# Residual sums kept in DRAM through the expert stage, and expert results numbered by graph, node, choice

## What was changed

Each group's residual sum is copied from `x1` to a DRAM tensor `x1_d` in the attention stage, by the SP queue, after the loads of x. In the expert stage the ACT queue brings it back into `x1` in 16 chunks, now with a graph on each partition and its nodes along the free axis. The number that a node's results carry is changed from (node, graph, choice) to (graph, node, choice), so the last stage reads `y_d` with a graph on each partition too, and the output store follows the same order. DVE waits once, before the last stage, for the 16 chunks.

```diff
--- before.py
+++ after.py
@@ -57,6 +57,7 @@
 
         rows_d = nc.dram_tensor("rows_d", [E * CAP + TP, ROW], I32).ap()
         y_d = nc.dram_tensor("y_d", [PAIRS, D], F32).ap()
+        x1_d = nc.dram_tensor("x1_d", [B, N, D], F32).ap()
 
         ps = ctx.enter_context(nc.psum_tensor("ps", [128, 8, 512], F32))
 
@@ -236,6 +237,8 @@
         s_hid_lo = sem("s_hid_lo")
         s_down_ps = sem("s_down_ps")
         s_yw = sem("s_yw")
+        s_x1_out = sem("s_x1_out")
+        s_x1_back = sem("s_x1_back")
         s_c_half = sem("s_c_half")
         s_c_sum = sem("s_c_sum")
         s_stored = sem("s_stored")
@@ -383,6 +386,11 @@
             with sp.Fori(4, B // CB) as i:
                 load_x(i)
 
+            x1_rows = x1_d.rearrange("b n d -> n b d")
+            with sp.Fori(0, NG) as g:
+                sp.wait_ge(s_x1, g + 1)
+                sp.dma_start(x1_rows[:, of(g), :], x1[:, of(g), :]).then_inc(s_x1_out, 16)
+
 
             sp.wait_ge(s_tab, 1)
             no_pair = pad[:, :].rearrange("p (c r) -> p c r", c=1).to_broadcast([128, TP // 128, ROW])
@@ -421,7 +429,7 @@
 
             for q in range(YB):
                 sp.wait_ge(s_y_out[q], 16 * TC * ((NT - q + YB - 1) // YB))
-            yv = y_d.rearrange("(n b k) d -> n b (k d)", n=N, k=2)
+            yv = y_d.rearrange("(b n k) d -> b n (k d)", n=N, k=2)
 
             def load_y(c, q):
                 sp.dma_start(y_in(q), yv[:, bass.ds(c * CB, CB), :]).then_inc(s_y_in[q], 16)
@@ -443,7 +451,7 @@
             pool.memset(pad[:, 0:D], 0).then_inc(s_const, 1)
             pool.memset(pad[:, D:D + 1].bitcast(F32), PAIRS + 1.0).then_inc(s_const, 1)
             pool.memset(pad[:, D + 1:ROW], 0).then_inc(s_const, 1)
-            pool.iota(ids[:, :], pattern=[[2, B]], base=1, channel_multiplier=2 * B).then_inc(s_const, 1)
+            pool.iota(ids[:, :], pattern=[[2 * N, B]], base=1, channel_multiplier=2).then_inc(s_const, 1)
             pool.iota(iota_i[:, 0:E], pattern=[[-1, E]], base=E, channel_multiplier=0).then_inc(s_const, 1)
             pool.iota(iota_i[:, E:2 * E], pattern=[[CAP, E]], base=0, channel_multiplier=0).then_inc(s_const, 1)
             pool.iota(iota_i[:, 2 * E:], pattern=[[1, NT]], base=0, channel_multiplier=0).then_inc(s_const, 1)
@@ -559,7 +567,16 @@
             act.wait_ge(s_tab, 1)
             act.activation(egap[:, 0:1], egap[:, 0:1], ACT.Gelu)
 
+            act.wait_ge(s_x1_out, 16 * NG)
+            act.wait_ge(s_xn, NG)
+
+            def x1_back(i):
+                v = bass.ds(i * CB, CB)
+                act.dma_start(x1[:, v, :], x1_d[:, v, :]).then_inc(s_x1_back, 16)
+
             def slot_b(s, k):
+                if k == 0 and not isinstance(s, int):
+                    x1_back((s - FIRST_B) // RB)
                 t, q = s + 1, (k + 1) % 2
                 if tile(t):
                     e = act.value_load(tabs[0:1, bass.ds(t + NT, 1)], min_val=0, max_val=E - 1)
@@ -585,11 +602,10 @@
                     last.then_inc(s_yw, 1)
             phase_b(act, slot_b)
 
-            ov = out.rearrange("b n d -> n b d")
             with act.Fori(0, B // CB) as i:
                 act.wait_ge(s_c_sum, i + 1)
                 v = bass.ds(i * CB, CB)
-                act.dma_start(ov[:, v, :], x1[:, v, :]).then_inc(s_stored, 16)
+                act.dma_start(out[:, v, :], x1[:, v, :]).then_inc(s_stored, 16)
 
 
         @block.vector
@@ -914,6 +930,7 @@
                                           ALU.subtract).then_inc(s_hid_lo, 1)
             phase_b(dve, slot_b)
 
+            dve.wait_ge(s_x1_back, 16 * (B // CB))
             with dve.Fori(0, B // CB // YB) as i:
                 for q in range(YB):
                     v = bass.ds(i * YB * CB + q * CB, CB)
```

## What the kernel has to compute

```python
def reference(x, adj, ...):
    x = x + gnn(layernorm(x), adj, W, a)          # per graph: softmax over masked neighbours, then elu
    x = x + ffn(layernorm(x), Wr, br, ...)
    return x

def ffn(x, ...):                                   # x as 16384 nodes x 128
    top_p, top_idx = top_k(softmax(xt @ Wr + br), 2)
    weights = top_p / top_p.sum(-1)
    xn = (xt - mu) * rsqrt(var + eps)
    h = gelu((xn * ln_g[e] + ln_b[e]) @ W1[e] + b1[e])    # 128 -> 512, for each chosen expert e
    y = h @ W2[e] + b2[e]                                 # 512 -> 128
    return (weights[:, :, None] * sel).sum(axis=1)        # sel: y of the two chosen experts
```

## Where the time went without the edit

| | |
|---|---|
| time, median of 3 runs | 957.55 us (956.14 to 960.44) |
| time of the profiled execution | 959.47 us |
| its span | 956.9 us |
| PE busy | 694.9 us (73%) |
| DVE busy | 703.2 us (73%) |
| ACT busy | 523.9 us (55%) |
| GpSimd busy | 588.2 us (61%) |
| expert stage (about 460 to 886 us): PE busy in 540 to 880 us | 329.7 of 340 us |
| last stage, 890 to 957 us: PE, ACT, GpSimd busy | 0 us |

### Profiler output for the unedited kernel

How to read it: one execution, slowest core, us unless ns; L and a number is a source line. 1 busy time by engine, 2 the same in 40 slices (tenths; PEclk the granted TensorE clock), 3 DMA queues, 4 the chain that set the end, 5 groups by cost and what they waited for, 6 DMA issues and landing times.

```text
span 956.9 us, 23190 instructions
## 1 busy us (share of the span) xinstructions
PE 694.9 (73%) x6066; PEld 508.0 (53%) x6067; DVE 703.2 (73%) x2408; ACT 523.9 (55%) x1308; POOL 588.2 (61%) x560
## 2 busy tenths in 40 slices
PE   2877777676866677410899999999999999995000
PEld 1666666565655566310566666666666666664000
DVE  5499988787879788960677777777777777773690
ACT  1587766666666667310566666666666666663000
POOL 0003777666576667775277777777777777777000
PEclk9998888787789789655899999999999999998555
DMA  3314531111111111117454434433444444441899
GB/s 106 99 46 143 170 92 49 49 43 49 37 52 46 49 43 52 51 54 156 70 96 87 84 81 89 89 81 82 89 89 85 92 87 96 82 89 31 354 412 287
DMA packets 176094, 94.24 MB, mean 98 GB/s; under 512 B 122981, under 2 KB 164764, under 8 KB 173992
## 3 DMA queue, kind: packets, MB, share of 16 engines
q1 hardware_dynamic: 142120, 51.17, 22.9%
q0 software_dynamic: 17280, 34.13, 11.1%
q10 hardware_dynamic: 16640, 8.39, 3.1%
HBM read 30.11 MB, written 46.74 MB: 80 GB/s over the span
## 4 chain that ended last, share of the span: by engine, by line
issue 31%; POOL 22%; DVE 13%; PE 12%; ACT 12%; DMA 4%; ACTq 1%; POOLq 1%; SPq 0%; DVEq 0%
POOL y_d L474 20%; ACT arena L546 4%; PE ps L1007 3%; ACT arena L535 3%; PE ps L941 3%; POOL rows_d L464 3%; DMA w2h<-y_d 2%; ACT arena L489 2%; PE ps L962 2%; PE ps L964 1%; DVE x L806 1%; DVE arena L743 1%; DVE nmx L749 1%; DVE st L637 1%; DVE x L921 1%
## 5 line engine op out<-in xcount | busy, mean ns | idle before, releaser
L474 POOL DMA_INDIRECT y_d<-yw,y_idx x284 | 328.6, 1157 | 108.4 <-issue 87.4
L464 POOL DMA_INDIRECT rows_d<-row_out,idx x256 | 257.2, 1005 | 188.4 <-issue 105.5
L572 ACT ACTIVATE arena<-ps,b1c 128x512 f32<-128x512 f32 x284 | 179.9, 684 | 53.6 <-PE ps L1053 46.3
L911 DVE CAST arena<-arena 128x1024 f16<-128x1024 f32 x142 | 106.2, 748 | 97.5 <-ACT arena L572 97.5
L913 DVE TENSOR_TENSOR arena<-arena 128x1024 f16<-128x1024 f32 x142 | 174.0, 1226 | 4.9
L1068 PE MATMUL ps<-w2h,arena 128*128 x2272 | 173.9, 219 | 0.0
L583 ACT ACTIVATE yw<-ps,w_sel 128x128 f32<-128x128 f32 x284 | 81.2, 369 | 133.1 <-PE ps L1068 133.1
L1068 PEld LDWEIGHTS ps<-w2h,arena 128*128 128x128 f16 x2272 | 136.0, 98 | 16.1 <-issue 16.1
L1051 PE MATMUL ps<-rT,w1h 128*128 128x512 f16 x284 | 109.0, 384 | 43.5 <-DMA rT<-rows_d 35.1
L941 PE MATMUL ps<-ident,arena 128*128 128x128 f32 x384 | 74.6, 327 | 62.3 <-ACT arena L546 28.9
L1068 PE MATMUL ps<-w2l,arena 128*128 x1136 | 109.8, 219 | 0.0
(11 more groups left out here) (171 smaller groups left out, 1105.8 us busy)
## 6 DMA issues: line engine op xcount, KB each, us to landing
x<-in_x_dram SPq DMA_DIRECT2D x16, 512.0 KB
out_dram<-x ACTq DMA_DIRECT2D x16, 512.0 KB, 6.2
y_d<-yw,y_idx POOLq DMA_INDIRECT x284
w_stage<-in_L_ffn_W_dram SPq DMA_DIRECT2D x16, 256.0 KB, 2.7
rows_d<-row_out,idx POOLq DMA_INDIRECT x256, 2.4
w1h<-y_d SPq DMA_DIRECT2D x4, 1024.0 KB, 7.7
w1l<-y_d SPq DMA_DIRECT2D x4, 1024.0 KB, 7.8
w2h<-y_d SPq DMA_DIRECT2D x4, 1024.0 KB, 7.8
```

Of the source, the lines that this page charges most:

```text
L464: pool.indirect_dma_start(rows_d[:, :], bass.IndirectOffsetOnAxis(ap=idx[:, kg, n:n + 1], axis=0), row_out[:, kg, n % GB, :], None).then_i ...
L474: pool.indirect_dma_start(y_d[:, :], bass.IndirectOffsetOnAxis(ap=y_idx[:, k, c:c + 1], axis=0), yw[:, k % YB, c, :], None, bounds_check=P ...
L572: last = act.activation(hid(q)[:, c, :], ps_up[:, c, :], ACT.Gelu, bias=b1c[:, bass.ds(e * HC + c, 1)], scale=1.0 / WS)
L911: dve.tensor_copy(hid_h(q)[:, v, :], hid(q)[:, v, :]).then_inc(s_hid_hi, 1)
```

## Timing with the edit

Change in run time: +1.4%.

The changed kernel takes 972.57 us (median of four runs, 967.92 to 973.63) against 958.51 us for the kernel before (956.14 to 960.44): a ratio of 1.0141, 95% interval 1.0106 to 1.0176. It is 1.4% slower, where 1% faster was forecast. The profiled execution is the fastest of the four, with a span of 966.0 us against the 956.9 us of the profile before, so the profiles show 9.1 of the some 14 us.

What follows compares the result with a forecast made beforehand. The prediction took the last stage to be bound by DMA before and after: 957.5 us, minus 10 for larger store pieces, plus 1 for added traffic and issues, gives 948.5, stated as 948 us, range 940 to 954.

Steps and rivals of the forecast that it cites:

- the charge for the 16 issues: Expert stage: 16 more transfers issued by ScalarE, idle over a third of the time; 1 us allowed, together with added traffic.
- The rival that was named: Attention: outgoing copies delay row scatters by 0.4 us a group, 32 groups cost 13 us, to 960 us; slower had chance 0.06.
- The traffic: 8.4 MB out in attention at DMA share 0.14, 8.4 MB back at 0.41; neither fills the engines.
- The gain in the last stage: Last stage, DMA-bound before and after: stores in 4 KB instead of 512-byte pieces save about 10 us.
- that term: Last stage's stores: DMA time falls from 29.7 us in 512-byte pieces to 19.3 us in 4 KB pieces.
- The 435 GB/s that the sum assumed for the stores: Last stage: rate taken from 16.8 MB of results read in 38.6 us, applied to the 4 KB stores, giving 19.3 us.

Runs made afterwards that it cites:

- the run without the way back: The changed kernel without the 16 transfers that bring the residual sums back in the expert stage: 951.68 us, 0.9925 of the kernel before.

## Review

### Why the prediction was wrong

**Main cause of the slowdown.** The 16 transfers that bring the residual sums back are issued from ScalarE's queue just ahead of a tile's Gelu activations, one in every fourth tile. This changes the moments at which GpSimd's scatters of results meet VectorE's subtractions (of 128x1024, two to a tile) in the expert stage. GpSimd was at its limit there already, so it became the engine that sets the pace: the scatters took 434.1 instead of 416.0 us from the first to the last. With everything else of the change kept, moving the issue to the SP queue gave 414.4 us and a kernel of 953.9 us; moving it behind the Gelu activations on ScalarE gave 415.1 us and 953.58 us; leaving the issue in its place and cutting each transfer from 512 KB to 4 KB gave 433.6 us and 971.54 us, against 972.57 us for the whole change. So the misplaced issue costs 19 us, and the rest of the change gains 5 us on the 958.51 us of the kernel before.

**The step that failed: the charge for the 16 issues.** The prediction reasoned that ScalarE issues 16 more transfers in a stage where it is idle over a third of the time, and allowed 1 us for these and the copies out together. It also said that no compute waits directly on the added transfers, which holds for their data but not for their issue. The idle share was right and answered the wrong question. Most of ScalarE's idle time lies behind the Gelu activations (1.84 us of waiting for matmuls in each tile). Ahead of them, where the issue was put, there was a gap of 0.74 us in every fourth tile, and the issue with the rest of ScalarE's queue work did not quite fit into it: the gap became 0.85 us. And the engine to ask about was GpSimd. The prediction looked at its attention work and not at its expert work, though the page showed it: 284 scatters of 1157 ns and the 0.31 us between them make 5.86 us a tile, where a tile lasted 5.87 us. With nothing left over, the 0.07 us by which the mean scatter grew (1157 to 1225 ns) went into the time 284 times, 19 us in all.

**How a small delay becomes 18 us.** A later Gelu by 0.11 us, 16 times, is 2 us and not 18. The rest is made between GpSimd and VectorE. In both kernels a scatter that starts while VectorE subtracts takes 1.55 to 1.69 us instead of 0.98, unless only the last 0.11 us of the subtraction are left (none started with a time between 0.11 and 0.69 us left); a cast holds it up in the same way (0.21 us left: 1.06 us). In the kernel before, mostly one scatter in four met the subtraction and the pattern repeated tile after tile: 69 of 284 scatters over 1.5 us, and the scatters of a tile began 2.0 to 2.4 us after ScalarE's last result for it, from tile 8 to tile 69 of 0 to 70. After the change it is 97, up to three in a tile, and GpSimd falls behind: this distance is 2.1 us at tile 8, 4.8 us at tile 16 and 8.0 us at tile 22. From tile 16 on VectorE, which may fill a buffer of row numbers only when the scatters of four tiles earlier have landed, waits for that in 34 tiles, 51.0 us in total; before, it never did. The tiles with such a wait last 6.41 us on the mean, the others from tile 4 on 5.79 us. That the delay of ScalarE costs nothing by itself was seen by taking a quarter of the scatters away in both kernels: the stage took 411.3 us without and 410.7 us with the 16 issues (one run of each). How exactly the later activations keep the pattern from settling, event by event, was not followed.

By the Trainium skill (SBUF — State Buffer, Who interferes with whom), VectorE and GpSimd share one read and one write port under an exclusive lock; an instruction of VectorE with two inputs in SBUF contends with a GpSimd instruction that reads SBUF, and which of the two has to wait is decided by who issued first. The traces agree: each of the 166 scatters of over 1.5 us in the two kernels, which take their row numbers from SBUF, starts within a subtraction whose two inputs lie in SBUF, and ends about 0.85 us after it. That the ports are the reason was not tested by a run.

**The rival that was named was the wrong one.** The strongest way to a slower kernel was said to be a delay of the row scatters in attention by the copies of the sums out to DRAM, to 960 us. That stage shows no loss: its 256 scatters took 257.2 us of GpSimd's time before and after, and the expert scatters began at 469.7 us before and 467.3 us after.

**The traffic was judged rightly.** 8.4 MB out during attention and 8.4 MB back during the expert stage were said to hurt nothing. With all of it kept and only the issuing queue changed, the kernel is 0.5% faster than before.

**The gain in the last stage was there, but smaller: 6.2 us of 10.** The prediction had the stage limited by DMA, with stores in 512-byte pieces costing 29.7 us and stores in 4 KB pieces 19.3 us. In the run without the way back, the store queue shows 2.2% of 948.9 us = 20.9 us. Summed over the packets of the traces instead of the page's rounded shares it is 29.2 and 20.5 us: that term saved 8.7 us, not 10.4. Of the other 2.5 us, 2.2 are time that the engines did not use, as the stage's DMA share was 0.97 over its 63.3 us and no longer 1.00; the loads of results took 40.6 us of the engines, 40.4 before. The 435 GB/s that the sum assumed for the stores was read off the loads, in a stretch that begins at 890 us. But the loads begin at 887.4 us, and they took 40.4 us of the engines instead of the 38.6 us of the sum, which is 415 GB/s. The bytes of the whole stage went at 398 GB/s on the mean (362 before), and at 422 GB/s from 907 to 960 us, where the share was full.

By the Trainium skill (DMA: Bandwidth & Descriptors, Where 436 GB/s comes from) about 435 GB/s is the most that the ports between the DMA engines and SBUF carry. The 422 GB/s measured over loads and stores together lie 3% below it.

**Without the misplaced issue** the rest of the change is worth what is left of the forecast: 953.58 and 953.9 us in two forms that do all the work, 0.5% faster than the kernel before and inside the range that was given (940 to 954 us), though at its very end.

### What to carry to other kernels

An engine's idle share says little about what an added instruction costs; look for the idle time right ahead of the place where it is put, and for what follows it. If scatters issued by GpSimd take about as long as a whole tile, GpSimd is a second bottleneck even though its busy share reads 61%: add the gap between scatters before comparing (5.86 us against 5.87 us here). And when two engines get in each other's way, count the long instances of an instruction in both traces, since a change elsewhere can move how often they meet.

### What was not expected of the hardware

- A GpSimd scatter of 128 rows takes 0.98 us when undisturbed and 1.55 to 1.69 us when it starts within a VectorE subtraction of 128x1024 that has 0.69 to 0.83 us left; it ends 0.85 us after the subtraction. With 0.11 us left or less it takes 0.98 us. The long form happened to a quarter of the scatters in the kernel before already.
- The time of the expert scatters fell into two groups, with nothing between them: 414.4, 414.9, 415.1 and 416.0 us in four kernels without an issue ahead of the Gelu activations, 433.6 and 434.1 us in the two with it and with all scatters.
- An issue that moves 4 KB costs the kernel as much at this place as one that moves 512 KB (971.54 and 972.57 us), and ScalarE's queue more: 0.59 us against 0.36 us.
- Stores from SBUF in 4 KB pieces took 20.5 us of the DMA engines for 8.39 MB (409 GB/s), in 512-byte pieces 29.2 us (287 GB/s).
